# Four-layer graph network: the second layer over 832 tiles of successive edges instead of 880 aligned ones

### What does this kernel compute?

```python
s, d = concatenate([src, loop]), concatenate([dst, loop])   # loops added
in_deg, out_deg = segment_sum(ones, d), segment_sum(ones, s)
xs = h * clip(in_deg, 1)[:, None] ** -0.5
x  = x + segment_sum(xs[s], d) * clip(out_deg, 1)[:, None] ** -0.5
```

### What does the change do?

The second layer gathers, multiplies and adds over the 832 tiles of the last layer, with the same 49 steps for shared tiles, in its steps 14 to 64. Its gathers go through the same function as the last layer's. The tables of sources and places are now made before the layer starts: POOL casts the windows, PE turns them, and DVE copies them out of PSUM while it waits for a root on ACT. The out-degrees are counted over 832 tiles (104 steps instead of 110), the walk over the blocks starts at step 109 and has 54 turns, where it started at 115 and had 57. For the first 65 steps the products use four PSUM banks in place of five. The list of each tile's block is loaded into two pieces of spare SBUF. Cut to what matters:

```diff
+        self.hist_tiles = -(-edges // (2 * QUAD * P)) * 2 * QUAD
...
-        HIST_STEPS = LIVE // 2
+        HIST_STEPS = sz.hist_tiles // (2 * QUAD)
         OUT_KNOWN = HIST_STEPS + BEHIND
-        FIRST = max(2 * TURNS_ALL, OUT_KNOWN + 1 + OUT_KNOWN % 2)
+        FIRST = max(2 * WTURNS_ALL, OUT_KNOWN + 1 + OUT_KNOWN % 2)
...
-        WHOLEP = PB[3][:, :]
-        SHAREDP = [PB[2 + r][:, 0:P] for r in range(2)]
+        WHOLEP = PSA[:, :, :, :].rearrange("p r j d -> p (r j d)").rearrange("p (k e) -> p k e", k=2)
+        SHAREDP = {2: [PB[k][:, 0:P] for k in (1, 3)], 4: [PB[k][:, 0:P] for k in (2, 3)]}
...
-        degree_phases = phased((0, four + [more[1]]), (WHOLES_READ, four + [more[1], more[3]]), (HIST_STEPS, four))
+        degree_phases = phased((0, four), (SHARED_READ, four + [more[1], more[3]]), (HIST_STEPS, four))
...
+            pool.wait_ge(windows_in, 64 * NC)
+            nc.gpsimd.tensor_copy(SRCM, SRCALL)
+            windows = DSTM[:, :, 1:P + 1]
+            nc.gpsimd.tensor_copy(windows, DSTM.bitcast(I32)[:, :, 1:P + 1]).then_inc(reordered, 1)
+            pool.wait_ge(reordered, 3)
+            nc.gpsimd.tensor_tensor(windows, windows, OFFW.unsqueeze(2).to_broadcast([P, NC, P]), ALU.add).then_inc(planned, 1)
+
+            def whole_gathers(n):
+
+                for q in range(WLIVE):
+                    slot = q % DEEP
+                    if q >= DEEP:
+                        pool.wait_ge(ps[n]["agg_done"], q - DEEP + 1)
+                    for j in range(QUAD):
+                        k = q * QUAD + j
+                        nc.gpsimd.indirect_dma_start(
+                            out=whole_rows(q, j), out_offset=None, in_=tab1,
+                            in_offset=bass.IndirectOffsetOnAxis(ap=SRCALL[:, k:k + 1], axis=0),
+                        ).then_inc(ps[n]["gathered"][slot], 16)
+
+            pool.wait_ge(planned, WHOLES_KNOWN)
             pool.wait_ge(table_out, 48)
-            pool_gathers(pool, 2, G1, tab1)
-
-            pool.wait_ge(mixed_out, 16 * TURNS_ALL)
+            whole_gathers(2)
...
+        def pe_shared(pe, n, q):
+
+            k = shared_at(q, 0)
+            if k is None:
+                return
+            s, base = shared_s, SHARED_BASE[n]
+            wait(pe, s["added"], base + k - 1)
+            ends = shared(pe, 1, k), shared(pe, 2, k)
+            pe.wait_ge(s["ready"], base + k + 1)
+            for e, where in enumerate(ends):
+                last = nc.tensor.matmul(SHAREDP[n][k % 2], SHAREDH[:, k % 4, e, :],
+                                        QT[:, bass.ds(where, 1), :].rearrange("p o d -> p (o d)"), start=e == 0, stop=e == 1)
+            last.then_inc(s["done"], 1)
...
-                some = (q - TURN_FROM) // QUAD
-                if q == TURN_FROM + some * QUAD and 0 <= some < len(SOME):
-                    pe.wait_ge(planned, WINDOWS_CAST)
-                    pe.wait_ge(planned, WINDOWS_CAST + some)
-                    k, first, end = SOME[some]
-                    for c_ in range(first, end):
-                        window = DSTM[:, c_, 1:P + 1] if k else SRCM[:, c_ * P:(c_ + 1) * P]
-                        last = nc.tensor.transpose(WHOLEP[:, (c_ - first) * P:(c_ - first + 1) * P], window, ident[:, :])
-                    last.then_inc(reckoned, 1)
...
-                pe_agg(pe, 2, degree_hot(q), bank_of(degree_phases, q), lambda j: G1[:, deep, j, :], D)
+                pe_agg(pe, 2, degree_hot(q), bank_of(degree_phases, q), lambda j: whole_rows(q, j), D)
+                pe_shared(pe, 2, q)
...
+            pe.wait_ge(ps[1]["rows_added"], T)
+            pe.wait_ge(planned, WINDOWS_CAST)
+            for k in range(2):
+                for c_ in range(NC):
+                    window = DSTM[:, c_, 1:P + 1] if k else SRCM[:, c_ * P:(c_ + 1) * P]
+                    last = nc.tensor.transpose(WHOLEP[:, k, c_ * P:(c_ + 1) * P], window, ident[:, :])
+            last.then_inc(reckoned, 1)
             pe_degree(pe)
...
+        def shared_add(dve, n, q, phases):
+
+            k = shared_at(q, SHARED_ADD)
+            if k is not None:
+                s, base = shared_s, SHARED_BASE[n]
+                dve.wait_ge(ps[n]["rows_added"], added_by(phases, q) * QUAD)
+                row = line_of(acc3, shared(dve, 0, k))
+                dve.wait_ge(s["done"], base + k + 1)
+                nc.vector.tensor_tensor(row, row, SHAREDP[n][k % 2], ALU.add).then_inc(s["added"], 1)
+            return k
+
+        def shared_hot(dve, n, q):
+
+            k = shared_at(q, 0)
+            if k is not None:
+                s, base = shared_s, SHARED_BASE[n]
+                wait(dve, s["done"], base + k - 3)
+                for e in range(2):
+                    where = shared(dve, 1 + e, k)
+                    last = nc.vector.tensor_scalar(SHAREDH[:, k % 4, e, :], IOTAP, RELALL[:, bass.ds(where, 1)], FARTHER[:, k:k + 1],
+                                                   ALU.subtract, ALU.is_equal)
+                last.then_inc(s["ready"], 1)
...
-                if q == CAST_AT:
-                    dve.wait_ge(windows_in, 64 * NC)
-                    c_(nc.vector.tensor_copy(SRCM, SRCALL))
-                    windows = DSTM[:, :, 1:P + 1]
-                    c_(nc.vector.tensor_copy(windows, DSTM.bitcast(I32)[:, :, 1:P + 1]))
-                    c_(nc.vector.tensor_tensor(windows, windows, OFFW.unsqueeze(2).to_broadcast([P, NC, P]), ALU.add))
-                    dve.sem_inc(planned, 1)
-                some = (q - PUT_FROM) // QUAD
-                if q == PUT_FROM + some * QUAD and 0 <= some < len(SOME):
-                    dve.wait_ge(reckoned, RANKS_SPREAD + some + 1)
-                    k, first, end = SOME[some]
-                    nc.vector.tensor_copy((RELALL if k else SRCALL)[:, first * P:end * P], WHOLEP[:, 0:(end - first) * P]).then_inc(planned, 1)
...
+                shared_hot(dve, 2, q)
...
-                    wait(dve, ps[2]["rows_added"], tiles_by(t, 0))
+                    wait(dve, ps[2]["rows_added"], whole_tiles_by(t))
+                    dve.wait_ge(shared_s["added"], NB)
...
+            def wholes():
+
+                dve.wait_ge(reckoned, WINDOWS_TURNED)
+                c(v_.tensor_copy(SRCALL, WHOLEP[:, 0, 0:T]))
+                c(v_.tensor_copy(RELALL, WHOLEP[:, 1, 0:T]))
+                dve.sem_inc(planned, 1)
+            spread(by=ALPHA2, meanwhile=wholes)
```

More of the change, by code:

```diff
@@ L173, in build @@
         BROWW = SRC[0:1, :]
+        SPLIT = 4 * D
+        BROW2 = [W[0:1, 5 * D:9 * D].bitcast(I32), SCR[0:1, 2560:2560 + T - SPLIT].bitcast(I32)]
         SRCM = MV[:, :, :, :].rearrange("p r j d -> p (r j d)")[:, 0:T]
@@ L322, in tiles_by, with whole_tiles_by @@
             return min(t * GROUP + more, LIVE * QUAD) if isinstance(t, int) else t * GROUP + more
+        def whole_tiles_by(t):
+            return min(t * GROUP, WLIVE * QUAD)
         def after(d):
             return QUAD * (TURNS_ALL - 1) + 2 + d - NQ
-        HIST_STEPS = LIVE // 2
+        HIST_STEPS = sz.hist_tiles // (2 * QUAD)
         OUT_KNOWN = HIST_STEPS + BEHIND
-        FIRST = max(2 * TURNS_ALL, OUT_KNOWN + 1 + OUT_KNOWN % 2)
+        FIRST = max(2 * WTURNS_ALL, OUT_KNOWN + 1 + OUT_KNOWN % 2)
         def early_turn(i, u, d, hist):
@@ L338, in early_turn @@
             t, r = i * (UNROLL // 2) + v // 2, v // 2 % 2
-            return (t, r) if not isinstance(t, int) or 0 <= t < TURNS_ALL else None
+            return (t, r) if not isinstance(t, int) or 0 <= t < WTURNS_ALL else None
         def early_steps(eng, fn, last):
[L344 to L359, removed]
+            for v in range(FIRST + 2 * (WTURNS_ALL - 1) + last + 1):
+                fn(v // UNROLL, v % UNROLL, v < HIST_STEPS)
         def group_of(i, u, d):
@@ L398, in build @@
         windows_in = sem("windows_in")
-        KEYS_KNOWN, WINDOWS_KNOWN, TURNS_KNOWN, SIG_IN, FILM_IN, TILES_KNOWN, TILES_MASKED, META_KNOWN, RANKED, LAID_OUT, WINDOWS_CAST = range(1, 12)
-        TOTALS, ORDER_KNOWN, W_COMBINED, TILES_TURNED, META_TURNED, RANKS_SPREAD = range(1, 7)
+        KEYS_KNOWN, WINDOWS_KNOWN, TURNS_KNOWN, SIG_IN, FILM_IN, TILES_KNOWN, TILES_MASKED, META_KNOWN, RANKED, LAID_OUT, WINDOWS_CAST, WHOLES_KNOWN = range(1, 13)
+        TOTALS, ORDER_KNOWN, W_COMBINED, TILES_TURNED, META_TURNED, RANKS_SPREAD, WINDOWS_TURNED = range(1, 8)
         turns_in = sem("turns_in")
@@ L429, in build @@
         out_stored = sem("out_stored")
-        shared_ready = sem("shared_ready")
-        shared_done = sem("shared_done")
-        shared_added = sem("shared_added")
+        shared_s = {k: sem(f"shared_{k}") for k in ("ready", "done", "added")}
+        SHARED_BASE = {2: 0, 4: NB}
         NE = NB + 1
@@ L554, in build @@
         LATE_FROM, WHOLE_KNOWN_AT, WHOLE_STORED_AT = 6 * UNROLL - RANK_READ, 32, 36
-        CAST_AT, TURN_FROM, PUT_FROM = 20, 24, 27
-        SOME = [(0, 0, 4), (0, 4, NC), (1, 0, 4), (1, 4, NC)]
         PRJ = G[:, 2048:4096]
@@ L746, in build @@
```

(105 more changed lines are left out.)

### What does the profiler show before the change?

The page is one execution under the profiler, slowest core; times in us unless marked ns, Lnnn a source line. Parts: engine busy times, 40 slices in busy tenths (PEclk is TensorE's granted clock), DMA queues, the critical chain, the costliest instruction groups (busy, mean ns, idle before and its releaser), DMA issues.

```text
span 5798.9 us, 62346 instructions
## 1 busy us (share of the span) xinstructions
PE 3154.6 (54%) x15785; PEld 2590.0 (45%) x15785; DVE 3097.2 (53%) x8346; ACT 1367.5 (24%) x2626; POOL 3371.6 (58%) x3531
## 2 busy tenths in 40 slices
PE   6445555545562444334445888887888445433344
PEld 4334444444452333333334666666666334433233
DVE  6556665656676555544443555555555345443344
ACT  2222222222211000001112444444434111211112
POOL 2566666666413666666664566655556466666664
PEclk9666777677775666666667888889889665565555
DMA  3466766666711111112224555555555311111111
GB/s 89 131 170 184 190 190 185 188 186 187 178 51 50 46 46 47 47 53 58 58 57 90 145 148 147 150 147 145 146 145 148 64 47 50 50 49 49 49 51 38
DMA packets 533613, 615.71 MB, mean 106 GB/s; under 512 B 95885, under 2 KB 418126, under 8 KB 533264
## 3 DMA queue, kind: packets, MB, share of 16 engines
q0 software_dynamic: 141168, 347.22, 23.2%
q1 hardware_dynamic: 392096, 264.52, 17.3%
HBM read 527.32 MB, written 84.05 MB: 105 GB/s over the span
## 4 chain that ended last, share of the span: by engine, by line
PE 27%; another core or an unknown queue 22%; issue 21%; DVE 21%; DVEq 5%; ACT 2%; DMA 1%; POOL 1%; SPq 0%; ACTq 0%; POOLq 0%
PE PSA L1116 9%; DVE ACCR L1679 9%; PE PB L1331 4%; PE PB L1335 4%; PE PB L1327 4%; PE PB L614 2%; DVEq L825 2%; PE PB L1271 1%; DVE H L1600 1%; DVE SCR L2183 1%; DVEq L1679 1%; DVE S L1660 1%; PE PB L607 1%; DVEq L833 1%
## 5 line engine op out<-in xcount | busy, mean ns | idle before, releaser
L880 POOL DMA_INDIRECT G<-tab,SRC x2640 | 2533.6, 960 | 1744.0 <-issue 774.7
L1679 DVE TENSOR_TENSOR ACCR<-ACCR,PSA 128x128 f32 (+2 forms) x3172 | 1022.3, 322 | 1073.7 <-remote 598.5
L944 POOL DMA_INDIRECT G<-tab,MV x783 | 739.4, 944 | 385.0 <-issue 223.1
L1116 PE MATMUL PSA<-G,S 128*128 128x128 f32 x2198 | 468.8, 373 | 388.4 <-DVE S L1660 207.4
L1116 PEld LDWEIGHTS PSA<-G,S 128*128 128x128 f32 x2198 | 406.8, 273 | 439.7 <-issue 429.7
L1271 PE MATMUL PB<-QTR,ST 128*128 x1792 | 373.1, 372 | 344.9 <-DVE SCR L2170 214.8
L1116 PE MATMUL PSA<-SCR,S 128*128 128x137 f32 (+1 forms) x2376 | 513.0, 372 | 26.2 <-DVE SCR L2183 16.9
L1271 PEld LDWEIGHTS PB<-QTR,ST 128*128 128x128 f32 x1792 | 328.0, 272 | 382.2 <-issue 381.1
L1116 PEld LDWEIGHTS PSA<-SCR,S 128*128 128x128 f32 x2376 | 454.1, 253 | 97.3 <-issue 57.6
L1660 DVE TENSOR_TENSOR S<-PB,REL 128x512 f32<-128x512 f32 x620 | 423.5, 683 | 2.9 <-issue 2.6
L1327 PE MATMUL PB<-W,SCR 128*128 128x128 f32 x1760 | 268.1, 285 | 115.4 <-issue 93.1
(11 more groups left out here) (438 smaller groups left out, 5131.2 us busy)
## 6 DMA issues: line engine op xcount, KB each, us to landing
mvd<-G SPq DMA_DIRECT2D x224, 256.0 KB
MV<-mvd SPq DMA_DIRECT2D x224, 256.0 KB
SCR<-in_ea_t SPq DMA_DIRECT2D x880, 64.0 KB
G<-tab,SRC POOLq DMA_INDIRECT x2640
S<-relt SPq DMA_DIRECT2D x224, 128.0 KB
SCR<-reld SPq DMA_DIRECT2D x110, 128.0 KB
S<-reld SPq DMA_DIRECT2D x110, 128.0 KB
G<-tab,MV POOLq DMA_INDIRECT x783
```

What stands on the lines that cost most here:

```text
L880: nc.gpsimd.indirect_dma_start(out=rows[:, slot, j, :], out_offset=None, in_=table, in_offset=bass.IndirectOffsetOnAxis(ap=SRC[:, k:k + 1] ...
L944: nc.gpsimd.indirect_dma_start(out=whole_rows(q, j), out_offset=None, in_=tab1, in_offset=bass.IndirectOffsetOnAxis(ap=SRCALL[:, k:k + 1], ...
L1116: last = nc.tensor.matmul(bank[:, j, 0:width], hot[:, j, :], rhs(j), start=True, stop=True)
L1679: v_.tensor_tensor(rows, rows, bank[:, j, 0:width], ALU.add).then_inc(s["rows_added"], 1)
```

### What were the times without the change?

| | |
|---|---|
| time, median of 3 runs | 4947.38 us |
| the profiled execution's own span | 5798.9 us |
| first layer and its projections | to about 1810 us of the span |
| second layer, from its first gather to the third's | 1810 to about 3123 us |
| third layer | to about 4572 us |
| fourth layer | to 5798.9 us |
| POOL busy over the span | 3371.6 us (58%) |
| PE busy | 3154.6 us (54%) |
| DVE busy | 3097.2 us (53%) |

### Faster or slower?

Run time went down by 1.3%.

The changed kernel takes 4885.6 us (4 runs, 4882.84 to 4888.65) against 4951.22 us for the kernel before (4 runs, 4945.21 to 4955.46: the three that gave 4947.38 us, and one more). The ratio is 0.9869, 95% interval 0.9855 to 0.9883: 65 us, or 1.3%, faster. The forecast was 4895 us, a saving of 52 us.

A forecast was written before the change was run, and what follows sets the result against it. The prediction took POOL's gathers to set the second layer's pace: 58 us saved for 48 gathers, less 2 for the seam and 4 for shared steps, net 52 us from 4947.38, giving 4895 us, range 4876 to 4922.

The forecast's parts named there:

- What a gather costs: Second layer, POOL: one gather takes about 1.43 us profiled; 48 fewer save 69 us there, scaled by 0.853 to 58.
- The shared steps: Second layer's half counting out-degrees: 49 steps take DVE 5.3 us against POOL's perhaps 4.9 unprofiled; 4 us allowed.
- The strongest way to the other side: Second layer: gathers at about 1.0 us, DVE's 5.3 us bounds 49 steps, kernel ends near 4965 us; slower 0.03.
- The seam: Before the second layer: POOL's casts cost nothing, two DVE copies, about 1 us each, add some 2 us.
- The tail: Block walk ending the second layer: 54 turns instead of 57, ending 14 steps behind the last quad in both; no change.

### Why was the prediction right?

The main cause is the number of gathers. POOL issues an indirect gather every 1.25 us (0.94 us of work, 0.30 us of issue) through the whole second layer, and nothing else holds it up: from the first to the last gather 1098.5 us passed before and 1037.4 after, 61 us less for 48 gathers less. With the changed kernel's other parts left aside, the old kernel with only the last 48 tiles and three block turns left out took 0.9860 of the time, the whole change 0.9869. The mechanism that was forecast is the one that acted; that the time came so close owes something to luck, as the sum at the end shows.

- **What a gather costs.** The prediction took 1.43 us per gather from a profiled execution that was 17% longer than the timed runs, and scaled 69 us down by 0.853 to 58. A second profiled execution of the same kernel, as long as a timed run, has 1.25 us and so 60 us. The scaling came close by luck: it takes the gather itself to be slower, while in the long execution the gathers also stood 1.25 us apart and pauses between them made the difference. The gathers' stretch happened to have grown much like the whole: 1258 us against 1098.5, or 15%, where the span had grown by 17%. Leaving the pauses out, 48 x 1.25 = 60 us could have been read from the first profile.
- **The shared steps.** The prediction allowed 4 us for 49 steps in which DVE has an add and two one-hots more; they cost nothing that can be measured. With these steps left out the kernel took 0.9871 of before, with them 0.9869, and from the first to the last gather 1038.0 and 1037.4 us. It had reckoned 5.3 us of DVE against 4.9 of POOL; measured were 4.97 against 4.99 to 5.00. The step was over-sized by 0.3 us, partly since the pair costs 0.64 to 0.7 us there and not 0.9. The concern was right in kind: with the one-hot pair made twice and awaited, a step took DVE 6.92 us, and the kernel was 53 us slower than the changed one; POOL then waited 67.7 us for PE to free buffers.
- **The strongest way to the other side**, gathers at about 1.0 us with DVE setting the pace, did not happen: gathers come every 1.25 us, as they had between the pauses of the first profile.
- **The seam.** Two copies out of PSUM were forecast at 2 us in sum. They take 1.09 us each, and the root on ACT that they were to hide behind had cost only 0.4 us of waiting, so they added 2.1 us there. The first gather starts 2.0 us later in the span, and 3.3 us later if counted from POOL's first copy behind the first layer (1437.70 to 1558.63 us before, 1436.45 to 1560.65 after). Of the other 1.2 us, 0.4 lie before the copies and 0.7 behind them; of these, 0.2 are in the table's store and 0.5 between its landing and the gather.
- **The tail.** "The tail does not change" was the step that failed. Between the last gather and the third layer's first, 45.6 us became 36.5. The turns behind the last quad are the same in number, as it had reckoned; but the old layer ended on 26 tiles without an edge, and their gathers are slow in the DMA engines (busy share 0.87 at 43 GB/s, last landing after 15.4 us). The 832 successive tiles end without such a row of empty ones, and their last gather landed after 3.5 us. With other rows for 24 of the empty tiles the old kernel took 0.9970 of its time and this pause of POOL fell to 33.4 us; with their indices put into the changed kernel the last landing rose again to 14.3 us and the pause to 46.9.

The sum in measured terms: -61 for the gathers, -9 for the tail, +2 for the seam make -68; the third layer took 4.5 us longer in that one execution, within its scatter of 1176.6 to 1188.2 us, and the fourth 0.7 us less, which gives the 64.3 us between the two spans. The forecast saving of 52 us was 13 short of the 65 measured: 9 for the tail, 4 for the allowance that was not needed and 3 for the gathers, less the third layer's scatter. That the time itself was off by only 9 us is partly luck: the forecast started from 4947.38 us, and the kernel before came out at 4951.22.

### What carries over to other kernels?

Where one engine issues at a fixed pace through a stage, the stage's price is the count times that pace, and other engines' work is free as long as each of their steps stays below it; work out that margin, since here it was about 0.02 us in 5. A ring of buffers absorbs a lag of about its own depth (here some 40 us); in the one case tried, what lay beyond was paid. Before numbers are read from a profile, compare its span with the timed runs; if it is longer, find out whether the instructions or the pauses between them have grown. Padding that costs an issue slot may cost more than that when it is fetched: spread the padding's indices over many rows (10 to 20 us here), or leave its transfers out.

### What did the runs show of the hardware?

An indirect gather of 128 rows of 512 bytes whose indices are those of an empty tile, by the kernel's padding one row 128 times, kept the 16 DMA engines busy for nearly seven times as long: 1.6 us against 0.24, worked out from the queue's share (88.9% against 18.9%) and its packets (356 against 512) in 20 us. All transfers together kept the engines busy for 0.91 of the time against 0.23. POOL issued 16 to 17 gathers in 20 us in both cases, so the data came more slowly than they were asked for, 43 GB/s against 66, and over 24 to 26 such gathers a backlog of 11 to 13 us built up (landing after 14.3 us against 3.5 in the changed kernel, and after 15.4 against 2.4 in the old one with its indices spread).

While POOL cast the windows and added their offsets (1459.28 to 1463.4 us of the changed kernel), DVE's products of two SBUF operands ran longer than their usual 0.55 us. Timeline of DVE:

```profile
1458.62 0.55 DVE L644 TENSOR_TENSOR G<-ACCR 128x384 f32<-128x384 f32 x1
...
1459.75 0.87 DVE L644 TENSOR_TENSOR G<-ACCR 128x384 f32<-128x384 f32 x1
...
1461.00 0.83 DVE L644 TENSOR_TENSOR G<-ACCR 128x384 f32<-128x384 f32 x1
...
1462.20 1.58 DVE L644 TENSOR_TENSOR G<-ACCR 128x384 f32<-128x384 f32 x1
```

The three that fall beside POOL's work took 0.87, 0.83 and 1.58 us, 1.6 us more in sum. The Trainium skill, page "SBUF — State Buffer", section "SBUF: two separate sides", says that DVE with two SBUF inputs and GpSimd share one pair of ports and that whoever starts first holds it for the whole instruction; the trace agrees in kind, as the first and the third ended 0.4 us after the POOL instruction beside which they began. Little of it reached the second layer's start: from POOL's first copy to the last DVE step before the root, the changed kernel took 98.7 us against 98.3, so only about 0.4 us of the 3.3 that the stretch behind the first layer gained can come from it.
